# Inputs repacked, values and second-layer keys projected in the fill, four feed-forward steps moved to GpSimd, and flat instruction lists

## The edit

The small constants lose their own load: the masks and the value biases travel with the first queries, the selector with the keys' first load, which also brings the context of batches 0 and 1. The rows of ones of `kbd` are loaded in two parts with a semaphore each, the rest of x ahead of them. On ScalarE's queue the rest of x turned and the feed-forward weights are issued before anything is waited for. The values of sequences 0 to 3 and the keys of layer 1 are projected before the first `pass_b`. `x_scales`, `x_up`, `h_scale` and `norm_ffn` go from VectorE to GpSimd. The exponentials have eight buffers in place of six. The loops over t are replaced by flat lists on all engines, in another order.

```diff
@@ -51,7 +51,7 @@
 QV = 1
 QS = 4
 RS = 4
-PR = 6
+PR = 8
 KVO = 4
 KP = 3 * R + PER
@@ -67,13 +67,12 @@
 W_Q, W_O = 512, 640
 BI_Q, BI_O, BI_2, BI_S = 0, 128, 384, 512
 BI_N = 513
-KI_B, KI_C = D, D + 6
-QI_W, QI_B, QI_X = D, 2 * D, 3 * D
-CI_A, CI_M, CI_V, CI_S = 0, KK // 2, KK // 2 + 64, KK // 2 + 66
-CI_N = CI_S + PER
-
-
-def build(nc, x_in, k_in, q_in, c_in, w_att, w_ffn0, w_ffn1, bias_row, b1_col, k_one, half_sel, out):
+KI_B, KI_S, KI_C = D, D + 6, D + 6 + PER
+CI_A, CI_M, CI_V, CI_N = 0, KK // 2, KK // 2 + 64, KK // 2 + 64 + L
+QI_W, QI_B, QI_M, QI_X = D, 2 * D, 3 * D, 3 * D + CI_N
+
+
+def build(nc, x_in, k_in, q_in, w_att, w_ffn0, w_ffn1, bias_row, b1_col, k_one, half_sel, out):
     with ExitStack() as ctx:
         def sb(name, shape, dt=F32):
@@ -88,12 +87,12 @@
         x = sb("x", [128, B, D])
         xb = sb("xb", [128, B, D])
         ki = sb("ki", [128, KI_C + B * KK])
-        wkf, kb, ctxt = ki[:, 0:D].rearrange("p (g n) -> p g n", g=G), ki[:, KI_B:KI_C], ki[:, KI_C:KI_C + B * KK]
+        wkf, kb, ctxt = ki[:, 0:D].rearrange("p (g n) -> p g n", g=G), ki[:, KI_B:KI_S], ki[:, KI_C:KI_C + B * KK]
+        sel = ki[0:KP, KI_S:KI_C]
         qi = sb("qi", [128, QI_X + B * S])
-        i32, wq0, bq0, xt = qi[:, 0:D], qi[:, QI_W:QI_B], qi[:, QI_B:QI_X], qi[:, QI_X:QI_X + B * S]
-        ci = sb("ci", [128, CI_N])
-        maska, maskb = ci[:, CI_A:CI_M].bitcast(BF16), ci[0:KK, CI_M:CI_V].bitcast(BF16)
-        bvc, sel = ci[:, CI_V:CI_S], ci[0:KP, CI_S:CI_N]
+        i32, wq0, bq0, xt = qi[:, 0:D], qi[:, QI_W:QI_B], qi[:, QI_B:QI_M], qi[:, QI_X:QI_X + B * S]
+        maska, maskb = qi[:, QI_M + CI_A:QI_M + CI_M].bitcast(BF16), qi[0:KK, QI_M + CI_M:QI_M + CI_V].bitcast(BF16)
+        bvc = qi[:, QI_M + CI_V:QI_X]
...
@@ -239,18 +238,18 @@
 
         @block.sync
         def _(sp):
-            sp.dma_start(ki[:, 0:KI_C + KK], k_in[:, 0:KI_C + KK]).then_inc(d_ki, 16)
+            sp.dma_start(ki[:, 0:KI_C + KF * KK], k_in[:, 0:KI_C + KF * KK]).then_inc(d_ki, 16)
             sp.dma_start(x[:, 0:2, :].rearrange("p b d -> p (b d)"), x_in[:, 0:2 * D]).then_inc(d_x0, 16)
-            sp.dma_start(ci[:, :], c_in).then_inc(d_ci, 16)
-            sp.dma_start(ki[:, KI_C + KK:KI_C + B * KK], k_in[:, KI_C + KK:KI_C + B * KK]).then_inc(d_ctx1, 16)
+            sp.dma_start(ki[:, KI_C + KF * KK:KI_C + B * KK], k_in[:, KI_C + KF * KK:KI_C + B * KK]).then_inc(d_ctx1, 16)
 
             def load_x():
 
                 sp.dma_start(x[:, 2:B, :].rearrange("p b d -> p (b d)"), x_in[:, 2 * D:B * D]).then_inc(d_x1, 16)
 
-            def load_ones():
-
-                sp.dma_start(kbd[3 * R:KP, :, :, 1:B, :].rearrange("p i g b k -> p (i g) (b k)"), k_one).then_inc(d_kone, 16)
+            def load_ones(b0, b1):
+
+                sp.dma_start(kbd[3 * R:KP, :, :, b0:b1, :].rearrange("p i g b k -> p (i g) (b k)"),
+                             k_one[:, :, (b0 - 1) * KK:(b1 - 1) * KK]).then_inc(d_kone1 if b0 == 1 else d_kone, 16)
 
             def load_wo():
@@ -317,40 +316,41 @@
                     sp.wait_ge(s_qsa, j + 1)
                 sp.dma_start(qs[3 * R:KP, j % QS, :, :], sht[:, j % 2, :]).then_inc(d_sh[j % 2], 16)
 
-            load_ones()
+            load_x()
+            load_ones(1, 2)
+            load_ones(2, 8)
             load_wo()
-            load_x()
             send_kf(1, 0, 2)
             send_k0(0, 0, 0, 4)
             send_k0(0, 2, 0, 4)
             send_k0(0, 1, 0, 4)
+            send_k0(1, 0, 0, 4)
             send_shift(1)
-            send_k0(1, 0, 0, 4)
             send_k0(1, 2, 0, 4)
             send_shift(2)
+            load_ffn1()
             send_k0(1, 1, 0, 4)
             send_shift(3)
             send_k1(0, 0)
             send_k1(0, 1)
             send_shift(4)
-            load_ffn1()
+            send_k1(0, 2)
             send_shift(5)
-            send_k1(0, 2)
-            send_shift(6)
             send_k1(1, 0)
             send_k1(1, 1)
-            send_shift(7)
+            send_shift(6)
             send_k1(1, 2)
             send_k1(2, 0)
-            send_shift(8)
+            send_shift(7)
             send_k1(2, 1)
             send_k1(2, 2)
+            send_shift(8)
             send_shift(9)
             send_k1(3, 0)
             send_k1(3, 1)
             send_shift(10)
+            send_shift(11)
             send_k1(3, 2)
-            send_shift(11)
             send_shift(12)
@@ -438,6 +438,36 @@
                     pool.wait_ge(s_tq, b - 1)
                 pool.tensor_scalar(xr2[:, r, :], xr[:, r, :], xa[:, r, 2:3], ROUND, ALU.mult, ALU.add).then_inc(s_xr2, 1)
 
+            def x_scales(b):
+                if b == 0:
+                    pool.wait_ge(s_ws, 4)
+                if b >= 2:
+                    pool.wait_ge(s_upc, b - 1)
+                    pool.wait_ge(s_th, b - 1)
+                pool.wait_ge(s_xa, b + 1)
+                pool.tensor_scalar(xsc[:, b % 2, 0:2], whalf[:, 0:2], xa[:, b % 2, 1:2], None,
+                                  ALU.mult).then_inc(s_xsc, 1)
+
+            def x_up(b):
+                r = b % 2
+                pool.wait_ge(s_xsc, b + 1)
+                pool.tensor_tensor(xsc[:, r, 2:3], xsc[:, r, 0:1], xsc[:, r, 1:2], ALU.mult).then_inc(s_xs2, 1)
+
+            def h_scale(b):
+                pool.wait_ge(s_ha, b + 1)
+                if b >= 2:
+                    pool.wait_ge(s_x2, b - 1)
+                pool.tensor_scalar(ha[:, b % 2, 3:4], whalf[:, 2:3], ha[:, b % 2, 1:2], None,
+                                  ALU.mult).then_inc(s_hsc, 1)
+
+            def norm_ffn(b):
+                pool.wait_ge(s_frs, b + 1)
+                if b >= 2:
+                    pool.wait_ge(s_xr2, b - 1)
+                    pool.wait_ge(s_xmax, b - 1)
+                pool.tensor_scalar(xr[:, b % 2, :], x[:, b, :], fmv[:, b % 2, 0:1], frs[:, b % 2:b % 2 + 1],
+                                  ALU.subtract, ALU.mult).then_inc(s_xr, 1)
+
             def hidden(b):
@@ -507,105 +537,161 @@
 
             zero_vx()
             center()
+            zero_kbd(0)
             rstd(0)
             rstd(1)
             identities()
             spread_kp(3)
-            zero_kbd(0)
+            rstd(2)
             hi_q(1)
             split_q(1)
             zero_kbd(1)
-            rstd(2)
             hi_q(2)
+            split_q(2)
             rstd(3)
-            split_q(2)
             rstd(4)
             hi_q(3)
+            split_q(3)
+            hi_q(4)
+            rstd(5)
             add_bias(0)
-            split_q(3)
-            rstd(5)
+            rstd(6)
             add_bias(1)
-            hi_q(4)
             split_q(4)
+            add_bias(2)
+            add_bias(3)
             rstd_ffn(0)
+            norm_ffn(0)
+            x_scales(0)
             hi_q(5)
+            x_up(0)
             x_round(0)
-            add_bias(2)
-            rstd(6)
+            split_q(5)
             rstd_ffn(1)
-            add_bias(3)
+            norm_ffn(1)
+            x_round(1)
+            hi_q(6)
+            split_q(6)
             hidden(0)
+            x_scales(1)
...
@@ -799,115 +885,219 @@
 
 
             load_wv()
+            load_xt()
+            load_ffn0()
+            center_copy(0)
             hi_kf(0, 0)
             hi_kf(0, 1)
-            load_ffn0()
             hi_kf(0, 2)
+            hi_kf(0, 3)
             spread_ka(1)
-            center_copy(0)
-            hi_kf(0, 3)
             hi_kf(1, 0)
             hi_kf(1, 1)
             hi_kf(1, 2)
+            hi_kf(1, 3)
             copy_qsa(0)
-            hi_kf(1, 3)
-            load_xt()
             hi_k(0, 0)
+            copy_v(0)
+            hi_k(0, 1)
+            copy_v(1)
             send_kf(1, 2, 4)
-            copy_v(0)
+            copy_qsa(1)
+            copy_v(2)
+            hi_k1(0)
+            shift_first()
             load_bias()
-            copy_qsa(1)
+            exp(0, 0)
+            exp(0, 1)
+            copy_v(3)
+            copy_qsa(2)
+            exp(0, 2)
+            exp(0, 3)
             center_copy(1)
+            hi_k1(1)
+            copy_ov(0)
             scale_weights()
-            shift_first()
-            exp(0, 0)
-            hi_k(0, 1)
-            exp(0, 1)
-            copy_v(1)
-            exp(0, 2)
-            copy_qsa(2)
-            exp(0, 3)
-            copy_ov(0)
+            copy_ot(0)
+            copy_qsa(3)
             exp(1, 0)
             exp(1, 1)
+            copy_v(4)
             exp(1, 2)
-            copy_ot(0)
-            copy_qsa(3)
             exp(1, 3)
             copy_ov(1)
+            exp(2, 0)
             copy_qsa(4)
-            exp(2, 0)
+            exp(2, 1)
+            exp(2, 2)
             copy_ot(1)
-            exp(2, 1)
             copy_xqt(0)
-            copy_v(2)
+            copy_v(5)
+            exp(2, 3)
             tanh(0)
...
@@ -1202,102 +1370,296 @@
 
 
+            stats(0)
+            stats(1)
```

(345 more changed lines are left out.)

792 lines of the change are left out of this document (574 added, 218 removed).

## The computation

```python
x = x + xattn(layernorm(x), ctx, L0)          # scores masked where key > query
x = x + ffn0(layernorm(x))                    # down(silu(gate(xq)) * up(xq)), each input rounded
x = x + xattn(layernorm(x), ctx, L1)
x = x + ffn1(layernorm(x))

def ffn1(x):
    lt = x[:, 1:17]; even, odd = lt[:, ::2], lt[:, 1::2]
    m1 = (even[:, :4, :, None] * odd[:, :4, None, :]).reshape(B, H, D)
    m2 = (even[:, 4:, :, None] * odd[:, 4:, None, :]).reshape(B, D, H)
    h = gelu(x @ W1.T + scale * einsum("bsd,bhd->bsh", x, m1) + b1)
    return h @ W2.T + scale * einsum("bsh,boh->bso", h, m2) + b2
```

## Where the time went without the edit

| what | value |
|---|---|
| time, median of 3 (lowest, highest) | 155.85 us (155.7, 158.11) |
| the profiled execution: its own time, its span | 156.1 us, 154.3 us |
| busy: TensorE, VectorE, ScalarE, GpSimd | 135.4, 131.7, 102.8, 74.7 us |
| TensorE's granted clock, mean of the span | 0.978 |
| chain of waits that ended last, largest shares | TensorE 53%, VectorE 17%, issue 13% |
| TensorE idle in 0 to 24 us / 24 to 70 us / 70 to 110 us | 7.5 / 0.7 / 5.4 us |
| GpSimd, 128x128 f32 scale and round (`x_round`), mean | 372 ns |
| GpSimd, 128x512 f32 product of the hidden layer (`hidden`), mean | 1270 ns |

### One profiled run, no edit

The page is one execution under the profiler, slowest core; times in us unless marked ns, Lnnn a source line. Parts: engine busy times, 40 slices in busy tenths (PEclk is TensorE's granted clock), DMA queues, the critical chain, the costliest instruction groups (busy, mean ns, idle before and its releaser), DMA issues.

```text
span 154.3 us, 4572 instructions
## 1 busy us (share of the span) xinstructions
PE 135.4 (88%) x1419; PEld 93.4 (61%) x1427; DVE 131.7 (85%) x407; ACT 102.8 (67%) x233; POOL 74.7 (48%) x145
## 2 busy tenths in 40 slices
PE   6639599999999999999979696979999999799992
PEld 2325266666565656767756464656766665577982
DVE  6758979989999999999999999988899957699761
ACT  3424286645959597979788888877677773654650
POOL 8657514924655325654447345443152371777300
PEclk9965999999999999999999999999999999999999
DMA  5994331010000400000010000000000000000031
GB/s 156 233 222 153 102 105 36 20 32 20 11 21 16 138 2 13 8 13 20 11 30 11 20 17 20 15 16 1 1 5 4 6 4 10 5 4 5 9 101 35
DMA packets 7419, 6.37 MB, mean 41 GB/s; under 512 B 3876, under 2 KB 6500, under 8 KB 7396
## 3 DMA queue, kind: packets, MB, share of 16 engines
q1 hardware_dynamic: 6060, 3.96, 10.2%
q10 hardware_dynamic: 1336, 2.13, 4.5%
HBM read 4.01 MB, written 0.52 MB: 29 GB/s over the span
## 4 chain that ended last, share of the span: by engine, by line
PE 53%; DVE 17%; issue 13%; ACT 6%; DMA 6%; ACTq 2%; POOL 1%; SPq 1%; DVEq 0%; another core or an unknown queue 0%; POOLq 0%
PE psO L1499 7%; PE psB L1482 6%; DMA ki<-k_in 6%; PE psX L1588 5%; PE psA L1462 5%; DVE mxn L1031 5%; PE psB L1579 4%; PE psA L1460 4%; PE psB L1478 3%; PE psX L1384 2%; PE psK L1507 2%; PE psO L1355 2%; ACT th L754 2%; PE psX L1519 2%; PE psX L1513 2%
## 5 line engine op out<-in xcount | busy, mean ns | idle before, releaser
L1031 DVE TENSOR_REDUCE mxn<-psA 128x4 f16<-128x480 f32 x64 | 40.8, 653 | 1.9 <-PE psA L1462 0.9
L727 ACT ACTIVATE pt<-psB 120x512 f32<-120x512 f32 x64 | 37.1, 598 | 6.0 <-PE psB L1482 5.1
L1482 PEld LDWEIGHTS psB<-qs,kbd 100*120 100x120 f16 x256 | 22.6, 133 | 5.8 <-issue 0.8
L1482 PE MATMUL psB<-qs,kbd 100*120 100x128 f16 x256 | 24.7, 220 | 0.2
L1462 PE MATMUL psA<-kbd,qs 100*128 100x480 f16 x64 | 23.7, 375 | 1.3 <-DVE mxn L1031 0.6
L1499 PE MATMUL psO<-pt,vx 120*18 120x128 f32 x512 | 19.9, 276 | 0.0
L424 POOL TENSOR_TENSOR rs<-ve,mhalf 128x1 f32<-128x1 f32 x24 | 13.2, 553 | 5.5 <-DVE ve L937 5.4
L1499 PEld LDWEIGHTS psO<-pt,vx 120*18 120x18 f32 x512 | 11.0, 97 | 8.0 <-issue 3.3
L413 POOL CAST qx<-qf 128x256 f16<-128x256 f32 x15 | 5.9, 395 | 18.7 <-DVE qf L1022 18.7
L1478 PE MATMUL psB<-ci,ibf 120*120 120x512 bf16 x32 | 12.6, 394 | 0.2 <-ACT qs L708 0.2
L733 ACT COPY ov<-psO 128x256 f32<-128x256 f32 x16 | 6.0, 372 | 9.9 <-PE psO L1499 9.9
(11 more groups left out here) (158 smaller groups left out, 317.7 us busy)
## 6 DMA issues: line engine op xcount, KB each, us to landing
wf<-w_ffn ACTq DMA_DIRECT2D x1, 768.0 KB, 10.4
kbd<-kh SPq DMA_DIRECT2D x32, 15.0 KB
wf<-w_ffn SPq DMA_DIRECT2D x1, 512.0 KB, 3.8
ev<-xhl SPq DMA_DIRECT2D x32, 1.5 KB
out<-x SPq DMA_DIRECT2D x8, 64.0 KB, 1.6
ki<-k_in SPq DMA_DIRECT2D x1, 420.0 KB, 8.6
x<-x_in SPq DMA_DIRECT2D x1, 384.0 KB, 12.0
qi<-q_in ACTq DMA_DIRECT2D x1, 384.0 KB, 3.1
```

The costliest lines, as they stand in the source:

```text
L727: act.activation(pt[:, u % PR, :], psB[0:KK, u % 2, :], ACT.Exp).then_inc(s_exp, 1)
L1031: dve.tensor_reduce(mxn[:, j % 2, g:H:G], psA[:, u % 2, 0:PER * KK].rearrange("p (i k) -> p i k", i=PER), AX.X, ALU.max, negate=True).then ...
L1482: mm = pe.matmul(psB[0:KK, u % 2, i * 128:(i + 1) * 128], kbd[:, i, g, b, :], qs[0:KP, j % QS, g, :], start=ly == 1, stop=True, skip_group ...
```

## Timing with the edit

Faster: a run takes 5.8% less time than it did.

| what | before | after |
|---|---|---|
| median | 155.96 us | 146.69 us |
| range, runs | 155.7 to 158.11, 4 | 146.18 to 147.64, 4 |
| ratio of the times, 95% interval | | 0.9417 [0.9367, 0.9468] |
| span of the profiled execution | 154.3 us | 144.3 us |
| busy: TensorE, VectorE, ScalarE, GpSimd | 135.4, 131.7, 102.8, 74.7 us | 131.0, 123.2, 100.9, 86.9 us |

A forecast was written before the change was run, and what follows sets the result against it. The prediction took TensorE to set the pace over most of the run, so time falls only where it waits or runs at the lower clock: 155.85 - 3 - 1 - 3 - 0.5 = 148.3 us, range 143.5 to 153.5.

The forecast's parts named there:

- the fill: From 6 to 12 us TensorE waits for loads; earlier loads and moved projections return 3 of 3.90 us idle time.
- The middle: From 70 to 110 us VectorE is the limit; moving four steps (11 us) to GpSimd returns 3 us, capped at 5.4.
- the slow clock: From 6 to 18 us TensorE is granted 0.76 and 0.67 of its clock; 1 us counted as gain.
- The second layer: The tail of the run, said to keep its order of inner and outer products; 0.5 us counted as gain.
- the way to a slower kernel: Scales waiting in GpSimd's list delay queries by 1.27 us in each of eight batches: 164 us; slower by over 2% 0.10.

## Afterwards

### Why the prediction was right in its sum and less so in its parts

**The main cause.** The change won 9.3 us (155.96 to 146.69 us), and 5.5 us of it come from the new order of the lists and the four feed-forward steps moved to GpSimd, together. With the steps moved in the old order the kernel ran at 0.9935 of the time of before, 1.0 us [0.2 to 1.9]; with the new order, the steps on VectorE and the old loads at 0.9882, 1.8 us [0.3 to 3.4]; with new order and moved steps at 0.9649, 5.5 us [3.7 to 7.2], about twice the sum of the two. The new loads on top of that bring it to 0.9417. The intervals leave the size of the joint part loose, but the traces show it too, in the stage with the feed-forward. A step here is one sequence in one layer (0 to 15), and steps 2 to 9 are taken from one copy of the heads' outputs to the other, in us:

| kernel | steps 2 to 9 | TensorE busy | VectorE busy |
|---|---|---|---|
| before | 55.8 | 50.9 | 53.4 |
| steps moved, old order | 54.7 | 50.7 | 47.7 |
| new order, steps on VectorE, old loads | 55.7 | 48.4 | 52.4 |
| new order, steps moved, old loads | 51.3 | 47.4 | 45.8 |
| changed | 51.2 | 48.1 | 45.8 |

Before, both engines were nearly full. The moved steps took work off VectorE alone, the new order off TensorE alone: it projects values and second-layer keys in the fill, which cost TensorE 4.2 us in these steps before and 1.2 us in the changed kernel. Each time the other engine stayed nearly as it was, and the stage got 1.1 and 0.1 us shorter (the latter with a stretch at a clock of 0.83, worth up to 1.7 us); with both relieved it got 4.5 us shorter. That the projections are the part of the new order that counts is a reading of these rows: they were not put back by themselves.

**The middle: the right engine, but not by itself.** The prediction said that VectorE was the limit from 70 to 110 us, that 11 us taken off it would return 3 us, and that TensorE's work stays, so that only its idle time can be won. The stage won 4.6 us, 2.8 us of them as less TensorE work in it (50.9 to 48.1 us) and 1.7 us as less idle time. The moved steps alone returned about 1 us. The 11 us were mis-sized, since VectorE's busy time fell by 6.4 us and 3.6 us of the normalisation had been a wait for GpSimd (last section); and in the old order VectorE then waited 2.8 us for GpSimd's hidden product, which it asks for too early in each round, and 2.5 us for scores. What TensorE lost to VectorE before stands in one group, the transpose of a step's output, which waits for `divide` in VectorE's list. First before, then with the steps moved alone, then the changed kernel, instruction groups of TensorE from 30 to 105 us (busy, mean ns, idle before):

```profile
L1513 PE MATMUL psX<-qi,on 128*128 128x128 f32 x10 | 3.2, 318 | 3.7 <-DVE on L1052 3.7
```

```profile
L1542 PE MATMUL psX<-qi,on 128*128 128x128 f32 x11 | 3.4, 311 | 2.5 <-DVE on L1114 2.5
```

```profile
L1877 PE MATMUL psX<-qi,on 128*128 128x128 f32 x10 | 3.0, 304 | 0.4 <-DVE qf L1212 0.4
```

TensorE's idle time ahead of this one transpose went from 3.7 us to 2.5 us by the move alone, to 1.7 us by the new order alone (steps on VectorE, old loads), and to 0.4 us with both. In the changed kernel VectorE itself is not without waits (28 to 105 us):

```profile
L1308 DVE TENSOR_REDUCE ha<-hid 128x1 f32<-128x512 f32 x8 | 5.4, 677 | 0.0
...
L1281 DVE TENSOR_REDUCE xa<-xr 128x1 f32<-128x128 f32 x8 | 2.3, 285 | 4.4 <-POOL xr L468 4.4
```

It does not wait for the hidden product, as it did with the steps moved alone, and waits 4.4 us for the normalised rows that GpSimd now makes.

**The fill: less than counted, and the clock's share is open.** The prediction counted 3 us for loads that arrive in time and 1 us for the slow clock. Up to step 2 the kernel won 2.6 us, though it also makes the projections there, and 0.9 us of this may be the clock's or a difference between executions. With the old loads put back into the changed kernel step 2 came at 44.5 us in place of 40.6, so the new order needs the new loads, though that execution also had a clock of 0.82 to 0.89 from 12 to 24 us; in the old order they moved step 2 not at all (42.6 against 42.4 us, one execution each). VectorE was busy 11.4 of the 12 us from 6 to 18 us there, which may be why. The wait for the small constants, 1.85 us in the profiled execution before, was 0.40 us in that of the old kernel with more warm-up, so one trace gives no firm price for it. The clock as a term of its own is neither shown nor ruled out: with warm-up matmuls that kept it at 1.00 through the old fill the ratio was 0.9982 [0.9925, 1.0038], which leaves room for the 1 us, and TensorE waited there for a part of the time it had saved. The old kernel's own runs, 19 of them, took 153.5 to 154.5 us where the mean clock was 0.989 and 155.3 to 155.8 us where it was 0.978; the changed kernel ran at 0.986 to 1.00, so a part of the 9.3 us may be the clock's.

**The second layer, counted too low.** The prediction gave 0.5 us to all that comes behind the middle. Steps 9 to 15 took 29.2 us before and 27.0 us in the changed kernel; the new order alone, without loads and moved steps, did that (27.2 us). TensorE was idle 2.0 us of these steps before, 0.3 us in the changed kernel and 0.4 us with the new order alone. Which part of the order does it was not taken apart. From step 15 on there was 0.6 us, but the old kernel with more warm-up, unchanged in that part, had as much: that this matches the 0.5 us is luck.

**A term at a wrong price that did not matter.** I priced the normalisation on GpSimd at 372 ns, after a step of the same shape that reads one scalar a row. It took 806 ns. In all GpSimd took on 12.8 us and was idle 40% of the span even so; what shows of the cost is VectorE's wait of 4.4 us above. Nor did the way to a slower kernel open that the prediction named, scales on GpSimd that wait for copies and hold up the queries behind them, to end at 164 us (a sum that also gives up the 3 us of the middle): the scales waited 1.3 and 1.5 us in all, and for VectorE's step sizes.

```profile
L468 POOL TENSOR_SCALAR xr<-x,fmv,frs 128x128 f32<-128x128 f32 x8 | 6.4, 806 | 0.7
...
L439 POOL TENSOR_SCALAR xr<-xr,xa 128x128 f32<-128x128 f32 x8 | 3.0, 372 | 3.2 <-DVE xa L1295 3.2
L448 POOL TENSOR_SCALAR xsc<-whalf,xa 128x2 f32<-128x2 f32 x8 | 2.5, 308 | 1.3 <-DVE xa L1288 1.3
L460 POOL TENSOR_SCALAR ha<-whalf,ha 128x1 f32<-128x1 f32 x8 | 2.4, 303 | 1.5 <-DVE ha L1315 1.5
```

The forecast 148.3 us was 1.6 us too high. Fill and middle were put at 4 and 3 us and gave 2.6 and 4.6; the 2.2 us of the second layer were missing. That the sum came so close is in part luck, since the errors of fill and middle cancel. What stays open: what the clock costs. The order of the lists, the projections moved into the fill and the eight buffers of exponentials were not taken apart, the new loads were not run alone, and another place for the four steps in VectorE's flat list was not tried.

### What to carry to other kernels

Where two engines are nearly full, taking work off one of them is worth little until the other is relieved too: here the four steps gave 0.65% in the old order, and 2.3% of the time of before separates the new order with and without them (0.9649 against 0.9882). Compare the busy time of both engines with the length of the stage, not the sum of an engine's durations with its idle time. After such a move, look at what the freed engine now waits for, and ask for that later in the round (the wait for the hidden product was 2.8 us in the old order and 0.0 in the new). When idle time on the main engine ends at one small group (here a transpose: 3.7, 2.5, 1.7 and 0.4 us), follow that group through every variant: it showed the joint effect more clearly than the totals.

### What the runs showed of the hardware

A VectorE step can wait for GpSimd inside its own duration, and is then not counted as idle. The 797 ns that the normalisation took on average on VectorE before the change were not its price. In the timeline of that kernel:

```profile
34.98 0.35 DVE L1209 TENSOR_SCALAR xr<-x,fmv,frs 128x128 f32<-128x128 f32 x1
...
49.92 1.26 POOL L448 TENSOR_TENSOR hid<-upc,gate 128x512 f32<-128x512 f32 x1
50.25 1.02 DVE L1209 TENSOR_SCALAR xr<-x,fmv,frs 128x128 f32<-128x128 f32 x1
...
66.44 1.27 POOL L448 TENSOR_TENSOR hid<-upc,gate 128x512 f32<-128x512 f32 x1
66.96 0.84 DVE L1209 TENSOR_SCALAR xr<-x,fmv,frs 128x128 f32<-128x128 f32 x1
```

The first took 0.35 us with GpSimd's product not yet begun. The other seven all started inside a product of GpSimd (two of them shown: 49.92 to 51.18 us, 66.44 to 67.71 us) and ended 0.07 to 0.09 us behind its end. Put back on VectorE in the new order, the median was 344 ns. So of the 6.4 us of this group some 2.8 us (eight times 0.35 us) were its own work, and the rest a wait that the move to GpSimd, or another order, takes away. The Trainium skill, "SBUF — State Buffer", "Who interferes with whom", says that VectorE and GpSimd share a pair of ports by an exclusive lock and that a `tensor_scalar` can take part in it when its operands allow it, the later one to issue being blocked to the end of the other. This trace agrees: the ends lie 0.07 to 0.09 us apart.

TensorE's busy time fell by 4 us at nearly the same recorded clock: 134.95 us in the old kernel with the steps moved (0.998), 130.95 us in the changed one (0.999). Some 1.0 us of this is two warm-up matmuls that the change leaves out. Most of the rest lies in groups that now run longer in one piece, the matmuls with values above all; first the old order, then the new:

```profile
L1511 PE MATMUL psB<-qs,kbd 100*120 100x128 f16 x256 | 24.7, 220 | 0.2
...
L1528 PE MATMUL psO<-pt,vx 120*18 120x128 f32 x512 | 19.9, 276 | 0.0
```

```profile
L1846 PE MATMUL psB<-qs,kbd 100*120 100x128 f16 x256 | 23.7, 220 | 0.0
...
L1863 PE MATMUL psO<-pt,vx 120*18 120x128 f32 x512 | 18.3, 275 | 0.0
```

The mean of one matmul is the same (276 and 275 ns), and the time in which any of the 512 runs is 1.6 us less, so in the profile, where the ends of matmuls are modelled, they overlap more where all four groups of heads follow each other. What of this shortened the whole was not measured by itself.
